# Feed-forward on one core: GpSimd rounds the next tile's x ahead of the tile's first weighting

### What does this kernel compute?

```python
def activation_quant(x):                       # per row
    s = 127 / jnp.clip(jnp.max(jnp.abs(x), axis=-1, keepdims=True), 1e-5, None)
    return jnp.clip(jnp.round(x * s), -128, 127) / s

def bit_linear(x, w):
    return jnp.einsum('bsh,oh->bso', activation_quant(x), weight_quant(w))

def ffn(x, w_gate, w_up, w_down, ln_weight):   # 512 -> 2048 -> 512
    h = silu(bit_linear(x, w_gate)) * bit_linear(x, w_up)
    h = ln_weight * (h * rsqrt(mean(h * h, axis=-1) + 1e-6))
    return bit_linear(h, w_down)

x = x + jnp.tanh(g_xattn[0]) * attention(layernorm(x), ctx_2048, Wq, Wk, Wv, Wo)
x = x + jnp.tanh(g_ffn[0]) * ffn(layernorm(x), w_gate, w_up, w_down, ln_weight)
```

### What was edited?

In a step of GpSimd, `round_x` comes behind `hidden_rstd` and ahead of `weighted(t, i, 0)`. `quant_x` comes behind `weighted(t, i, 1)` in place of ahead of it. The operations, their sizes and their semaphores stay as they are.

```diff
                 if last:
                     hidden_rstd(t - 1, 1 - i)
-                if now:
-                    weighted(t, i, 0)
                 if x1_:
                     round_x(t + 1, 1 - i)
+                if now:
+                    weighted(t, i, 0)
+                    weighted(t, i, 1)
                 if x2:
                     quant_x(t + 2, i)
                 if now:
-                    weighted(t, i, 1)
                     weighted(t, i, 2)
                     weighted(t, i, 3)
```

More of the change, by code:

```diff
@@ L1294, in step @@
                     hidden_rstd(t - 1, 1 - i)
+                if x1_:
+                    round_x(t + 1, 1 - i)
                 if now:
                     weighted(t, i, 0)
-                if x1_:
-                    round_x(t + 1, 1 - i)
+                    weighted(t, i, 1)
                 if x2:
```

### What does the profiler show before the change?

One profiled execution on the slowest core, in us unless ns is written; L12 is line 12 of the kernel. 1 busy time (PEld: TensorE's weight loads), 2 busy tenths in 40 slices (PEclk: granted clock), 3 DMA queues, 4 the chain that ended last, 5 costly groups with the idle time before them and its releaser, 6 DMA issues. The chain is left out here.

```text
span 2126.2 us, 39106 instructions
## 1 busy us (share of the span) xinstructions
PE 2030.5 (95%) x13850; PEld 1356.6 (64%) x13850; DVE 1517.9 (71%) x3912; ACT 1012.5 (48%) x2292; POOL 338.7 (16%) x380
## 2 busy tenths in 40 slices
PE   4789999999999999999999999999999977999998
PEld 2457777777777777777777777777777753444443
DVE  6776667666666666777777777777666656888885
ACT  6653443333344433333444433433333325888886
POOL 0000000000000000000000000000000006888885
PEclk9899999999999999999999999999999998999999
DMA  9323343534353534355544544555443252444444
GB/s 301 103 62 68 92 93 87 100 81 102 82 101 80 104 84 102 82 118 111 113 111 110 110 110 110 110 112 110 93 100 61 62 137 83 110 110 111 111 111 92
DMA packets 520852, 219.34 MB, mean 103 GB/s; under 512 B 469872, under 2 KB 473968, under 8 KB 520560
## 3 DMA queue, kind: packets, MB, share of 16 engines
q1 hardware_dynamic: 520688, 217.17, 44.8%
HBM read 82.84 MB, written 23.07 MB: 50 GB/s over the span
## 5 line engine op out<-in xcount | busy, mean ns | idle before, releaser
L550 ACT ACTIVATE QK<-ps 128x512 f16<-128x512 f32 x256 | 152.8, 597 | 953.9 <-PE ps L976 953.9
L976 PE MATMUL ps<-xcT,w_k 128*128 128x256 f16 x3072 | 381.0, 274 | 9.4 <-DVE w_q L758 9.4
L987 PE MATMUL ps<-w_v,xcT 128*128 128x512 f16 x1536 | 373.1, 381 | 12.5 <-DVE VO L726 10.0
L1028 PE MATMUL ps<-w_o,OT 128*128 128x512 f16 x1536 | 375.1, 381 | 7.8 <-DVE w_o L758 7.8
L976 PE MATMUL ps<-xcT,w_q 128*128 128x256 f16 x3072 | 377.6, 273 | 2.0 <-DVE w_q L758 2.0
L976 PEld LDWEIGHTS ps<-xcT,w_q 128*128 128x128 f16 x3072 | 300.8, 98 | 90.8 <-DVE w_q L758 2.5
L976 PEld LDWEIGHTS ps<-xcT,w_k 128*128 128x128 f16 x3072 | 302.2, 98 | 45.9 <-issue 9.5
L825 DVE SCALAR_TENSOR_TENSOR QK<-ps,QK 128x512 f16<-128x512 f32 x256 | 176.8, 691 | 193.1 <-ACT QK L550 192.8
L558 ACT ACTIVATE Pf<-ps,nb_,bscl 128x256 f32<-128x256 f32 x512 | 283.0, 561 | 34.4 <-DVE nb_ L805 33.9
L1028 PEld LDWEIGHTS ps<-w_o,OT 128*128 128x128 f16 x1536 | 150.7, 98 | 187.8 <-issue 10.4
L1519 PE MATMUL fps<-w_v,xT 128*128 128x512 bf16 x1024 | 234.9, 384 | 26.5 <-DMA xT<-xq 26.0
(11 more groups left out here) (134 smaller groups left out, 1888.6 us busy)
## 6 DMA issues: line engine op xcount, KB each, us to landing
craw<-in_ctx_dram SPq DMA_DIRECT2D x16, 512.0 KB, 3.8
xraw<-in_x_dram SPq DMA_DIRECT2D x16, 512.0 KB, 4.5
PT<-Ps SPq DMA_TRANSPOSE x512, 2.5
resid<-in_x_dram SPq DMA_DIRECT2D x16, 512.0 KB, 4.1
x<-resid SPq DMA_DIRECT2D x16, 512.0 KB, 3.0
VO<-in_L_ffn_w_gate_dram SPq DMA_DIRECT2D x32, 256.0 KB, 2.9
VO<-in_L_ffn_w_up_dram SPq DMA_DIRECT2D x32, 256.0 KB, 2.9
VO<-in_L_ffn_w_down_dram SPq DMA_DIRECT2D x32, 256.0 KB, 3.0
```

What stands on the lines that cost most here:

```text
L976: done = nc.tensor.matmul(QKp[i % 2][:, side * S:(side + 1) * S], w[:, i // Q, pw, kt, i % Q * P:(i % Q + 1) * P], xcT[:, par, side, pm, k ...
L987: done = nc.tensor.matmul(bank[:, :], xcT[:, par, 1, pm, kt, t * P:(t + 1) * P], w_view["v"][:, group, pw, kt, :], start=(kt == 0 and (pm, ...
L1028: done = nc.tensor.matmul(Yp[t][:, :], OT[:, i % 2, po, t * P:(t + 1) * P], w_view["o"][:, i // Q, pw, i % Q, :], start=(i == 0 and (po, p ...
```

### What were the times without the change?

| | before |
|---|---|
| median of 3 runs | 2128.72 us (2128.63 to 2131.02) |
| the profiled execution: time, span | 2128.04 us, 2126.2 us |
| TensorE busy over the span | 2030.5 us (95%) |
| VectorE busy | 1517.9 us (71%) |
| ScalarE busy | 1012.5 us (48%) |
| GpSimd busy | 338.7 us (16%) |
| from 1900 to 2050 us (feed-forward): TensorE, VectorE, ScalarE, GpSimd busy | 147.40, 128.89, 127.45, 120.81 of 150 us |
| granted TensorE clock from 1900 to 2050 us | 1.00 |

### What happened to the run time?

Change in run time: +0.55%.

| | before | after |
|---|---|---|
| median | 2129.0 us (2128.63 to 2131.02, 5 runs) | 2141.17 us (2136.26 to 2142.97, 5 runs) |
| ratio to before | | 1.0055, 95% interval 1.0042 to 1.0068 |
| the profiled execution: time, span | 2128.04, 2126.2 us | 2139.86, 2138.1 us |
| 1900 to 2050 us: TensorE, VectorE, ScalarE, GpSimd busy | 147.40, 128.89, 127.45, 120.81 us | 140.85, 124.18, 118.94, 116.38 us |
| granted TensorE clock, 1900 to 2050 us | 1.00 | 1.00 |

The kernel became slower by about 12 us. The last line is the difference of two starts of `hidden_rstd`'s power, by 20: (2015.22 - 1800.97) / 20 before, (2025.66 - 1802.10) / 20 after.

A forecast was written before the change was run, and what follows sets the result against it. TensorE was taken to bound the kernel before, at 10.76 us a tile; afterwards a GpSimd-VectorE ring of 4.3 + 7.07 = 11.4 us. Some 29 tiles at about 0.6 us, +17.5 us, less 0 to 1: 2146 us, between 2136 and 2157.

The forecast's parts named there:

- the first weighting is delayed past both roundings and VectorE waits for it: GpSimd's first weighting ends 4.3 us after the mean's power; VectorE's maximum of quarter 0 waits about 1.9 us for it.
- the second rounding: GpSimd's second rounding of the next x, a term of the 4.3 us, taken as some 1.65 us.
- The remainder of the ring: VectorE from the maximum of quarter 0 to the next power: 8.36 us less the 1.29 us wait, 7.07 us.
- TensorE bounds the kernel before, with slack on VectorE: Feed-forward stage before: TensorE sets the 10.76 us a tile; VectorE's 1.29 us wait for the second weighting is slack.
- the transposed x lands earlier and TensorE's 0.21 us goes: Rounding of the next x starts 1.25 us earlier, so TensorE's 0.21 us wait for the transposed x disappears.
- the x power's new place is harmless: On GpSimd, the power for x two tiles ahead, behind the second weighting, is still ready long before its reader.
- The sum: Whole kernel: some 29 of 32 tiles about 0.6 us longer, +17.5 us, less 0 to 1 us at the start.
- 0 to 1 us at the start: Start of the feed-forward stage, where TensorE waits for the first transposed x: 0 to 1 us given back.

### Why the direction was right and the account was not

**The main cause.** Each tile of the feed-forward stage is a ring: the power of the hidden mean on GpSimd, GpSimd's work up to the weighted quarter that VectorE waits for, then VectorE's order from the maximum of that quarter to the next mean and so to the next power. With both roundings ahead of the first weighting, VectorE's maximum of quarter 0 began 4.19 us after the power, behind a wait of 1.79 us, and the rest of VectorE's order took 6.99 us: 11.18 us a tile, where the kernel before took 10.71 us. Over 27 tiles that is 12.6 us; the start and the end of the stage gave back 5.0 us of it. With that maximum put behind the third hidden quarter on VectorE, and all of GpSimd's order as changed, a tile took 10.37 us and the kernel 2117.17 us against 2141.17 us.

**That the first weighting is delayed past both roundings and VectorE waits for it: right.** The prediction had this maximum begin 4.3 us after the power; it began after 4.19 us. The difference is the second rounding, taken as some 1.65 us to the next instruction from a row of 1.66 us; it was 2006.17 - 2004.71 = 1.46 us, and the other terms together came out 0.07 us longer. The remainder of the ring was forecast at 7.07 us and took 6.99 us. So a tile was forecast at 11.4 us and took 11.18 us.

**That TensorE bounds the kernel before, with slack on VectorE: wrong.** It was read from TensorE working almost without a break (147.40 of 150 us in the stretch) and from its only named wait, 0.21 us a tile. The kernel before was paced by a ring of the same kind, through the second weighting: 6.47 us from the power to the maximum of quarter 1 (first weighting, both roundings, the power for x, second weighting), and 4.29 us from there to the next power. The wait of 1.29 us before that maximum was taken for slack; it was the place where the ring closed. With 4 of TensorE's 48 products a tile left out, the kernel took 2128.37 us (ratio 0.9992) and a tile the same 10.71 us. With the power for x alone moved behind the second weighting, the ring lost that power, and the kernel took 2122.03 us, 10.43 us a tile. The pace did not pass from TensorE to a ring; it passed from one ring to a longer one. TensorE's own 48 products need 10.36 us. That this error did not spoil the forecast of the time is luck: the sum started from the measured 10.76 us a tile, and that number is the same whatever sets it.

The Trainium skill, Perfetto Trace Analysis, section Identifying the Most-Contended Engine, says that the busy share of matmuls is not a good measure of how close TensorE is to its limit, because pipelined matmuls look smaller in a trace; it would judge by the share of peak throughput and by the busy share of weight loads. The trace agrees on the matmuls: they were busy for 147.40 of 150 us where a twelfth of the products could go for nothing, and for 149.26 us in each of the two kernels that ran close to TensorE's own pace, the one with the power for x moved alone (10.43 us a tile) and the one with VectorE's maximum put behind the third hidden quarter (10.37 us). The weight loads hardly tell these apart either: 64.61 us before, 67.18 and 67.99 us in these two.

**That the transposed x lands earlier and TensorE's 0.21 us goes: wrong.** The wait grew to 0.66 us. The rounded x was handed over 2006.28 - 2003.29 = 2.99 us after the power in place of 2008.92 - 2004.46 = 4.46 us, but the power itself comes 11.18 us after the last one, and TensorE, with the same 48 products, has more time left over in each tile. What it waits for by name is not what sets the pace: the pace got 0.47 us longer and this wait 0.45 us.

**That the x power's new place is harmless: right, and more than that.** The prediction gave it no price and called it ready long before its reader. In the changed kernel it ended at 2009.14 + 0.57 = 2009.71 us, and VectorE's next step of the scale began at 2011.44 us. Without its move, the rounding's move alone gave 2155.83 us (11.74 us a tile), since that power needs a mean that VectorE forms only behind the maximum of quarter 0. Alone, the move of that power made the kernel 7 us faster. The two halves are not a sum: -7, +27 and together +12 us against the kernel before.

**The sum.** Forecast were 29 tiles at 0.6 us, +17.5 us, less 0 to 1 us at the start, all of it in the feed-forward stage. Measured in the profiled pair, the stage took 7.65 us longer: 27 tiles at 0.47 us, +12.6 us, less 3.1 us at the start and 1.9 us at the end. Per tile, the ring was forecast 0.2 us too long (4.31 us for GpSimd's part, which took 4.19 us, and 7.07 us for VectorE's, which took 6.99 us), and the pace before was 10.71 us where one tile's 10.76 us was used.

The start gave back more than the 0 to 1 us of the forecast. The first transposed x no longer stood behind a weighting that itself waited for the first hidden quarter, and TensorE's wait of 1.84 us ahead of the second tile was gone. The stage's first 64 products also took less time, 14.9 us at a granted clock of 0.92 against 16.6 us at 0.87 over the stretch with the wait. They took 15.0 to 16.0 us in the two other kernels without that wait and 17.9 to 18.0 us in the two with it; whether the missing wait caused this, no run isolated. The 1.9 us at the end were not isolated either.

In the same pair the part ahead of the feed-forward stage was 4.25 us longer after. Nearly all of that arose in attention, whose instructions are the same: 2.40 us within the first 61 us, and 1.69 us in attention's last 12 products, which took 4.44 us at a granted clock of 0.62 in place of 2.75 us at 1.00. It was 1 to 5 us longer in the profiled executions of the four other variants as well. So a third of the 11.9 us by which the profiled span grew is not shown to be of the change, and the measured time lies nearer to the forecast than the change's own 7.65 us in the stage would have put it. That part of the agreement is luck.

### What carries over to other kernels?

In a pipeline whose engines keep fixed orders, add up rings before naming a bound: start at one instruction, follow each wait until the same instruction of the next tile, and compare the sum with the tile's time. If it closes with no time left over, that ring is the bound, however busy another engine looks, and a wait of 1.3 us on an engine with a busy share of 86% can lie on it. Then move what nobody in the ring needs behind the instruction that closes it, on the producer's side (the power for x, 7 us) or give the waiting engine other work to do first (the maximum, 24 us against the changed kernel and 12 us against the kernel before).

### What did the runs show of the hardware that was not expected?

The second rounding (128x512, f32 to bf16, on GpSimd) took 1.50 us in nearly all tiles after the change and 1.69 us on average before. Before, it ran beside VectorE's centring of x, and the groups of both kernels over the feed-forward stage show the size of it. Of before:

```profile
L1278 POOL TENSOR_SCALAR xq<-xc 128x512 bf16<-128x512 f32 x32 | 54.1, 1689 | 5.9 <-issue 5.5 <-POOL xc L1274 0.4
...
L1267 POOL TENSOR_TENSOR xst<-xst,cst 128x1 f32<-128x1 f32 x32 | 6.3, 198 | 5.0 <-DVE xst L1389 5.0
```

Of after:

```profile
L1278 POOL TENSOR_SCALAR xq<-xc 128x512 bf16<-128x512 f32 x32 | 48.1, 1504 | 5.9 <-issue 5.5 <-POOL xc L1274 0.4
...
L1267 POOL TENSOR_TENSOR xst<-xst,cst 128x1 f32<-128x1 f32 x32 | 13.5, 423 | 5.0 <-DVE xst L1389 5.0
```

The rounding got 0.19 us shorter, and the small addition of the x power, which now falls on the centring, went from 0.198 to 0.423 us. It began 0.11 us behind the centring there; with the rounding's move alone it began 0.04 us behind the centring and took 0.19 us, the centring 0.51 us. In the kernel before the centring usually kept its 0.49 us and the rounding beside it took the loss, but once it was the other way: 0.79 us for the centring and 1.50 us for the rounding. In the kernel with VectorE's maximum put behind the third hidden quarter the centring itself took 1.59 us where a weighting began 0.03 us behind it, and 0.49 us in the tile after, where the weighting began 0.11 us behind it; the weighting pairs took 2.69 and 2.75 us in place of 2.50 us. The Trainium skill, GPSIMD Engine Reference, section Specifications, says that GpSimd shares its SBUF interfaces with VectorE, and that VectorE's instructions in a 2-port mode or with two SBUF inputs contend with it. The rows agree in so far as the rounding, the addition and the centring took longer only where a centring and an operation of GpSimd ran at the same time; which of the two loses, and which mode the centring runs in, no run here isolates.
